# Score halves in two banks, and look-ups and node products spread over other groups of a tile

### What does this kernel compute?

```python
# graph layer: messages of the edges, summed at their target, then per node
agg = segment_sum(messages, dst)
u = mish(concatenate([xn, agg]) @ W3 + b3)
x = x + layernorm(xn + u @ W4 + b4) * gamma + beta          # xn: layernorm of x
# memory layer, 8 heads, 2 x 256 keys, 8 picks a head
f = layernorm(x)
q = (f @ Wq + bq).reshape(-1, 8, 128)
s1, s2 = q[..., :64] @ keys[:, 0].T, q[..., 64:] @ keys[:, 1].T   # per head, 256 scores each
# top 8 of each half, the 64 sums of pairs, top 8 of those: 64 indices a node
inner = einsum("bd,bhkd->bhk", f, w_down[indices])
vals = relu(inner) * softmax(scores)
out = x + einsum("bhk,bhkd->bd", vals, w_up[indices])
```

### What does the change do?

The two score halves of a head are written to two banks, with no wait between them. Look-ups of two heads stand in groups one, three, four and five (they stood in two to five), and group two has the node products alone. Parts of a group's weighted products stand between a producer and its consumer. Both node banks become one, and the queries of two heads lie in one bank. Fillers (matmuls whose result is not used) go from 12 to 2 and from 6 to 3.

```diff
--- before.py
+++ after.py
@@ -411,7 +411,7 @@
         mvy, at = carve(at, R, 2)
         lvy, at = carve(at, R, 2)
         Work = namedtuple("Work", "A MU XN aT xT MX y xf st mv lv px pt")
-        steady = Work(A, MU, XN, aT, xnT3, MX, x2n, xfn, sty, mvy, lvy, banks[3], banks[2])
+        steady = Work(A, MU, XN, aT, xnT3, MX, x2n, xfn, sty, mvy, lvy, banks[3], banks[3])
         second = steady._replace(px=banks[0], pt=banks[1])
         junk, at = carve(at, R, 2, D)
         dg, at = carve(at, R, DSLOTS, 128)
@@ -461,10 +461,18 @@
         comb = small(D)
         FIN = 11
         HH = HEADS // 2
-
-
-        q_bank = (banks[7], banks[4])
-        s_bank = banks[5:7]
+        LOOK_AT = {0: 0, 2: 2, 3: 4, 4: 6}
+
+
+        q_bank = banks[7]
+        q_bank0 = (banks[3], banks[7])
+        s_bank = (banks[5:7], (banks[2], banks[4]))
+
+        def query_out(tq, h):
+
+            if static(tq) and tq == 0:
+                return q_bank0[h % 2][:, 0:R]
+            return q_bank[:, 128 * (h % 2):128 * (h % 2) + R]
         by_chunk = lambda bank: bank[:, :].rearrange("p (k r) -> p k r", k=KC)[:, :, 0:R]
 
 
@@ -599,14 +607,14 @@
 
                 def look_up_head(tq, h):
                     q = tq * HEADS + h
-                    act.wait_ge(f_q, q + 1)
+                    act.wait_ge(f_q, q + 1 if static(tq) and tq == 0 else q + 2 - h % 2)
                     need(act, f_s, 2 * (q - 1))
-                    act.activation(qh[:, h % 2, 0:R], q_bank[h % 2][:, 0:R], ACT.Identity,
+                    act.activation(qh[:, h % 2, 0:R], query_out(tq, h), ACT.Identity,
                                    bias=bqc[:, h:h + 1]).then_inc(f_qs, 1)
 
                 def transposed(tq):
                     act.wait_ge(f_T, tq + 1)
-                    act.activation(xqT[:, :, 0:R], by_chunk(banks[4]), ACT.Copy).then_inc(f_xT, 1)
+                    act.activation(xqT[:, :, 0:R], by_chunk(q_bank), ACT.Copy).then_inc(f_xT, 1)
 
                 def keep_xf(tq, s, w=steady):
                     act.wait_ge(m_xf, tq + 1)
@@ -620,10 +628,6 @@
                 def exps(n, lo=0, hi=HEADS):
                     act.wait_ge(f_fin, n * FIN + 2)
                     act.activation(ex[:, lo:hi], ex[:, lo:hi], ACT.Exp).then_inc(f_e, 1)
-
-                def node_first(u):
-                    node_xn(u)
-                    node_agg(u)
 
                 node_xn(0, first)
                 node_xn(1, second)
@@ -652,14 +656,31 @@
 
                 def tile(s, i, look, node):
                     t = 2 * i + s
+
+                    def diagonal(j):
+                        act.wait_ge(f_in, t * PICKS + j + 1)
+                        if not static(t) or t * PICKS + j >= DSLOTS:
+                            act.wait_ge(f_pe, t * PICKS + j - DSLOTS + 1)
+                        act.activation(dg[:, j % DSLOTS, 0:R], ident[0:R, 0:R], ACT.Relu,
+                                       scale=inner[:, s, j:j + 1]).then_inc(f_dg, 1)
+
                     for h in range(HEADS):
-                        if look and h == 1:
+                        if look and h == 0:
                             transposed(t + 1)
                         if node and h == 1:
-                            node_first(t + 2)
-                        if look and 1 <= h <= 4:
-                            look_up_head(t + 1, 2 * h - 2)
-                            look_up_head(t + 1, 2 * h - 1)
+                            node_agg(t + 2)
+                        if node and h == 4:
+                            node_h(t + 2)
+                        if look and h == 6:
+                            exps(t + 2)
+                        ahead = 4 if h < 2 else 2
+                        for j in range(h * TOPK, h * TOPK + ahead):
+                            diagonal(j)
+                        if node and h == 1:
+                            node_xn(t + 2)
+                        if look and h in LOOK_AT:
+                            look_up_head(t + 1, LOOK_AT[h])
+                            look_up_head(t + 1, LOOK_AT[h] + 1)
                         if look and h == 2:
                             keep_xf(t + 1, 1 - s)
                         if look and h == 4:
@@ -669,18 +690,10 @@
                                 node_exp(t + 2)
                             if h == 3:
                                 node_log(t + 2)
-                            if h == 4:
-                                node_h(t + 2)
                             if h in (6, 7):
                                 node_norm(t + 2, h - 6)
-                        if look and h == 6:
-                            exps(t + 2)
-                        for j in range(h * TOPK, (h + 1) * TOPK):
-                            act.wait_ge(f_in, t * PICKS + j + 1)
-                            if not static(t) or t * PICKS + j >= DSLOTS:
-                                act.wait_ge(f_pe, t * PICKS + j - DSLOTS + 1)
-                            act.activation(dg[:, j % DSLOTS, 0:R], ident[0:R, 0:R], ACT.Relu,
-                                           scale=inner[:, s, j:j + 1]).then_inc(f_dg, 1)
+                        for j in range(h * TOPK + ahead, (h + 1) * TOPK):
+                            diagonal(j)
                 run_tiles(act, tile)
 
         def nodes_dve(dve):
@@ -737,10 +750,10 @@
                     q = tq * HEADS + h
                     wait_alone(dve, f_s, 2 * q + 2)
                     for a in range(2):
-                        sc = s_bank[h % 2][0:R, NKEYS * a:NKEYS * (a + 1)]
+                        sc = s_bank[h % 2][a][0:R, 0:NKEYS]
                         dve.max(out=top[:, h, a, :], in_=sc).then_inc(f_m, 1)
                     for a in range(2):
-                        sc = s_bank[h % 2][0:R, NKEYS * a:NKEYS * (a + 1)]
+                        sc = s_bank[h % 2][a][0:R, 0:NKEYS]
                         wait_alone(dve, f_m, 2 * q + a + 1)
                         last = dve.max_index(topi[:, h, a, :], top[:, h, a, :], sc)
                     last.then_inc(f_top, 1)
@@ -863,12 +876,13 @@
 
                 def node_Tx(u, w=steady):
                     rows_landed(pe, u)
-                    free(pe, m_y1, u)
+                    if not static(u) or u >= 2:
+                        pe.wait_ge(m_aT, u + 1)
                     transposes(w.px, w.XN[:, 0, :]).then_inc(m_Tx, 1)
 
                 def node_T(u, w=steady):
                     pe.wait_ge(m_ag, u + 1)
-                    free(pe, m_hT, u)
+                    free(pe, m_y1, u)
                     transposes(w.pt, w.A[:, 0, :]).then_inc(m_T, 1)
 
                 def node_w3x(u, w=steady):
@@ -880,6 +894,7 @@
                     products(w.px, w.aT, w3a, first=False).then_inc(m_3, 1)
 
                 def node_T2(u, w=steady):
+                    pe.wait_ge(m_x, u + 1)
                     pe.wait_ge(m_h, u + 1)
                     transposes(w.pt, w.MX).then_inc(m_T2, 1)
 
@@ -892,14 +907,19 @@
                 def transposed(tq, w=steady):
                     pe.wait_ge(m_xf, tq + 1)
                     need(pe, f_qs, tq * HEADS)
-                    transposes(banks[4], w.xf).then_inc(f_T, 1)
+                    transposes(q_bank, w.xf).then_inc(f_T, 1)
 
                 def queries(tq, h):
                     q = tq * HEADS + h
                     pe.wait_ge(f_xT, tq + 1)
-                    need(pe, f_qs, q - 1)
+                    if static(tq) and tq == 0:
+                        need(pe, f_qs, q - 1)
+                        if h % 2 == 0:
+                            pe.wait_ge(m_y1, 1)
+                    else:
+                        pe.wait_ge(f_qs, q - h % 2)
                     for k in range(KC):
-                        last = pe.matmul(q_bank[h % 2][:, 0:R], wq[:, k, 128 * h:128 * (h + 1)], xqT[:, k, 0:R],
+                        last = pe.matmul(query_out(tq, h), wq[:, k, 128 * h:128 * (h + 1)], xqT[:, k, 0:R],
                                          start=(k == 0), stop=(k == KC - 1))
                     last.then_inc(f_q, 1)
 
@@ -909,9 +929,7 @@
                     need(pe, f_top, q - 1)
                     for a in range(2):
                         half = slice(HALF * a, HALF * (a + 1))
-                        if a:
-                            pe.wait_ge(f_s, 2 * q + 1)
-                        pe.matmul(s_bank[h % 2][0:R, NKEYS * a:NKEYS * (a + 1)], qh[half, h % 2, 0:R],
+                        pe.matmul(s_bank[h % 2][a][0:R, 0:NKEYS], qh[half, h % 2, 0:R],
                                          keys[half, NKEYS * h:NKEYS * (h + 1)], start=True, stop=True).then_inc(f_s, 1)
 
                 def keep_clock(n):
@@ -924,7 +942,7 @@
                 node_Tx(1, second)
                 node_w3x(0, first)
                 node_w3x(1, second)
-                keep_clock(12)
+                keep_clock(2)
                 node_T(0, first)
                 node_T(1, second)
                 node_w3(0, first)
@@ -933,7 +951,7 @@
                 node_w4(0, first)
```

(41 more changed lines are left out.)

### What does the profiler show before the change?

One profiled execution on the slowest core, in us unless ns is written; L12 is line 12 of the kernel. 1 busy time (PEld: TensorE's weight loads), 2 busy tenths in 40 slices (PEclk: granted clock), 3 DMA queues, 4 the chain that ended last, 5 costly groups with the idle time before them and its releaser, 6 DMA issues.

```text
span 1966.8 us, 26542 instructions
## 1 busy us (share of the span) xinstructions
PE 1769.2 (90%) x5230; PEld 814.0 (41%) x5230; DVE 1432.6 (73%) x3470; ACT 1088.9 (55%) x1769; POOL 1352.8 (69%) x1180
## 2 busy tenths in 40 slices
PE   7859999999999999999869998989798979898887
PEld 3324444444444444444335454535353435344321
DVE  2167888888788888887376878787778777878854
ACT  2167999999999999998213333333333333333322
POOL 2066888888888888886146577767676767676775
PEclk9979999999999999999979999999999989999899
DMA  8396888888888888887259799989898989898997
GB/s 302 124 309 126 168 168 169 168 171 170 169 168 169 169 170 172 168 168 139 43 224 372 294 396 368 398 322 405 334 390 315 399 340 382 312 400 318 391 394 311
DMA packets 175543, 515.09 MB, mean 262 GB/s; under 512 B 21871, under 2 KB 33006, under 8 KB 175312
## 3 DMA queue, kind: packets, MB, share of 16 engines
q0 software_dynamic: 144992, 473.51, 77.5%
q1 hardware_dynamic: 28032, 36.13, 5.3%
q10 hardware_dynamic: 2416, 4.46, 0.7%
HBM read 453.77 MB, written 60.23 MB: 261 GB/s over the span
## 4 chain that ended last, share of the span: by engine, by line
PE 53%; DVE 14%; issue 13%; ACT 7%; DMA 5%; POOL 2%; SPq 1%; DVEq 0%; ACTq 0%; POOLq 0%
PE bank L968 17%; PE bank L1174 15%; PE bank L859 5%; PE bank L1167 4%; ACT wide L1061 4%; PE bank L902 4%; PE bank L914 4%; DMA wide<-in_w_du,w 3%; DVE wide L1090 3%; PE bank L1151 3%; DVE wide L1129 3%; POOL wide L556 2%; DVE wide L835 2%; ACT wide L1072 1%; DMA wide<-in_ea_t 1%
## 5 line engine op out<-in xcount | busy, mean ns | idle before, releaser
L556 POOL DMA_INDIRECT wide<-in_w_du,w x620 | 656.3, 1058 | 325.3 <-issue 139.2
L968 PE MATMUL bank<-wide 128*128 128x512 f32 x1240 | 590.9, 626 | 91.3 <-ACT wide L682 87.3
L1174 PE MATMUL bank<-w,wide 128*128 128x512 f32 x1344 | 614.5, 600 | 0.0
L835 DVE SCALAR_TENSOR_TENSOR wide<-wide,w 128x512 f32<-128x512 f32 x620 | 435.8, 750 | 99.1 <-DMA wide<-in_w_du,w 89.3
L968 PEld LDWEIGHTS bank<-wide 128*128 128x128 f32 x1240 | 237.3, 199 | 432.8 <-issue 232.8
L682 ACT ACTIVATE wide<-ident,w 128x128 f32<-128x128 f32 x640 | 232.6, 398 | 318.9 <-DVE wide L835 305.9
L1174 PEld LDWEIGHTS bank<-w,wide 128*128 128x128 f32 x1344 | 242.8, 191 | 304.8 <-issue 304.6
L1032 POOL DMA_INDIRECT agg_d<-wide x168 | 287.0, 1708 | 66.0 <-issue 26.5
L1018 POOL DMA_INDIRECT wide<-P_d,wide x168 | 201.2, 1197 | 126.0 <-DVE wide L1104 75.8
L1129 DVE SCALAR_TENSOR_TENSOR wide<-wide 128x1024 f32<-128x1024 f32 (+1 forms) x172 | 206.5, 1200 | 61.9 <-ACT wide L1061 61.5
L1058 ACT ACTIVATE wide<-wide 128x1024 f32<-128x1024 f32 (+1 forms) x172 | 177.5, 1032 | 92.3 <-DVE wide L1090 85.9
(11 more groups left out here) (108 smaller groups left out, 1551.6 us busy)
## 6 DMA issues: line engine op xcount, KB each, us to landing
wide<-in_w_du,w POOLq DMA_INDIRECT x620, 6.9
agg_d<-wide POOLq DMA_DIRECT2D x22, 256.0 KB, 10.6
wide<-in_ea_t SPq DMA_DIRECT2D x84, 64.0 KB, 3.2
wide<-in_x SPq DMA_DIRECT2D x20, 256.0 KB, 6.8
wide<-agg_d SPq DMA_DIRECT2D x20, 256.0 KB, 7.8
w1a<-in_W SPq DMA_DIRECT2D x4, 1024.0 KB, 11.1
wide<-P_d,wide POOLq DMA_INDIRECT x168, 4.3
wide<-Q_d,wide POOLq DMA_INDIRECT x168, 3.8
```

The source lines that it names most:

```text
L556: pool.indirect_dma_start(out=ring[k], out_offset=None, in_=w_du, in_offset=bass.IndirectOffsetOnAxis(ap=idx[:, s, j:j + 1], axis=0), boun ...
L835: dve.scalar_tensor_tensor(junk[:, j % 2, :], ring[j % RING][:, 0:D], prob[:, s, h, k:k + 1], xc[:, s, :], ALU.mult, ALU.mult, accum_out=i ...
L968: pe.matmul(banks[s][0:R, :], dg[:, j % DSLOTS, 0:R], ring[j % RING][:, D:2 * D], start=(j == 0), stop=(j == PICKS - 1)).then_inc(f_pe, 1)
L1174: last = pe.matmul(Wb[t % 2][0:R, :], hT[:, t % 2, k, 0:R], w2[:, k, :], start=(k == 0), stop=(k == KC - 1))
```

### How long did it take before?

| | before |
|---|---|
| median time | 1969.33 us |
| profiled execution, its time | 1970.19 us |
| its span | 1966.8 us |
| TensorE (PE) busy | 1769.2 us, 90% |
| VectorE (DVE) busy | 1432.6 us, 73% |
| GpSimd (POOL) busy | 1352.8 us, 69% |
| ScalarE (ACT) busy | 1088.9 us, 55% |
| chain that ended last | PE 53%, DVE 14%, issue 13%, ACT 7%, DMA 5% |

### Faster or slower?

Run time went down by 1.4%.

The kernel after takes 1940.37 us (median of 4 runs, 1938.92 to 1941.04), the kernel before 1967.59 us in the same comparison: ratio 0.9863, 95% interval 0.9842 to 0.9885, 27.2 us less. The profiled execution of the kernel after has a span of 1938.8 us against 1966.8.

What follows compares the result with a forecast made beforehand. TensorE was taken as the tightest engine, but lumpily, busy 88.7 of 96.15 us a tile. About 3.5 us a tile, 31 us for nine, plus 3 us in the start-up gave 1935 us, range 1903 to 1962.

Steps and rivals of the forecast that it cites:

- The saving on scores: Score halves in the node tiles: dropping the wait between them saves 2.5 us a tile, up to 6 us if side by side.
- 3 us of TensorE's 7.0 us pause and part of GpSimd's wait would go: Node tiles: spreading the look-up lump saves 3 us of TensorE's 7.0 us waiting for diagonals and part of GpSimd's wait.
- GpSimd could make a tile in about 78 us, TensorE in about 84: Node tiles: the time each engine could reach for one tile, about 78 us for GpSimd and about 84 for TensorE.
- Two waits of 1.1 us for the first diagonals of groups one and two: Groups one and two of a tile: first diagonals stand behind an uncovered copy, costing about 1.1 us, twice a tile.
- The merged banks are hidden behind products: Node transposes of a tile: they share one bank, hidden behind two products; no cost was counted.
- Start-up, 3 us: Start-up: thirteen of eighteen fillers go, about 11 us of TensorE, but it mostly waits for others, so 3 us saved.
- The net of about 3.5 us a tile: Node tiles: 2.5 + 3 - 2.2 = 3.3 us, with some overlap about 3.5 us a tile, 31 us for nine.
- The rival: Node tiles: more TensorE-ScalarE meetings and group six's selection cost 5 us against 2.5 saved, about 1990 us; slower 0.08.

### Why the time was right and the sum behind it was not

The forecast was 1935 us with a range of 1903 to 1962; 1940.37 us came, 27.2 us less than before where 34 were expected. That the two lie so close is luck: errors in the sum cancelled. In the spans of the profiled executions, 28.0 us apart, the start-up gave 10.5 us where 3 were counted, and the tiles 17.5 where 31 were.

**The main cause is that the two score halves of a head run side by side on TensorE, with no wait between them.** Two heads take 1.13 us of it instead of 2.37. With the wait between the halves put back and all else kept, the kernel took 1978.55 us: the halves side by side are worth 38.2 us, more than the whole gain, and the rest of the change together costs about 10 us. With the look-ups in their old places they were worth 37.3 us (1950.53 against 1987.87). That it pays so well fits the profile before, where TensorE was busy in 88.7 of the 96.2 us of a tile, more than any other engine: 82% of the 46.6 us by which its scores differ reach the end.

- *The saving on scores, 2.5 us a tile with some overlap on top.* The mechanism was right, the size was not. By the estimate of 0.22 us for a record of 256 columns, which comes from fillers, removing only the wait would leave 1.75 us for the eight records of two heads. They took 1.13 us, so most of the overlap that was named as an upper bound came true. That is 5.0 us a tile by these lengths and 4.5 by busy time (9.03 against 4.54 us in one tile of each kernel), and with the start-up's eight heads 46.5 us of busy time in all. By the same estimate the handover and the overlap have about equal parts in it, 0.62 us each for two heads; no run separates them. The Trainium skill, "TensorEngine Tiling (Array Packing)", Key Properties, says that tiles of the array load and multiply independently; by it the two halves of 64 rows could run in parallel, and the trace agrees with 1.13 us for work that would take 1.75 in a row by that estimate. Its Restrictions and Gotchas say that different row tiles write to different PSUM banks; the two banks of the change fit that, and no run here put both halves into one bank without the wait.
- *3 us of TensorE's 7.0 us pause and part of GpSimd's wait would go.* This step failed. GpSimd did wait less for TensorE (10.3 us in a tile against 18.2) and VectorE less for scores (6.0 against 10.7), but TensorE's pause grew from 6.3 to about 8.1 us. Between the last scores of a tile and the restart VectorE needs the same time, 23.7 us before and 24.0 after (from 1461.18 to 1484.89 and from 1532.53 to 1556.51), for look-up, node sums, eight inner products and the selection of picks. What TensorE has to do meanwhile shrank: 16 weighted products stood behind the node's last products, now 14, since two of group five were pulled ahead of the scores; two products are 1.8 us. The other runs agree: the pause is 6.3 to 6.6 us in most tiles with the old places, and 8.05 with the new places and the wait between the halves put back. With the selection made 2.5 us longer the kernel took 1963.23 us, 22.9 us more, so the pause is part of every tile's period.
- *GpSimd could make a tile in about 78 us, TensorE in about 84.* The 78 takes all of GpSimd's 18.2 us for waiting that could go, but 15 of those 17 waits are gaps of about 0.30 us, which also stand between fetches that wait for nothing. A fetch starts every 1.31 us (1.00 us busy, 0.30 between), so 64 of them take at least 84 us, an estimate from the trace. The 84 for TensorE is worked out from no row; after the change it was busy for 82.9 us of a tile. So after the change GpSimd seems to have no more room than TensorE; no run here tested what a faster fetch would give.
- *Two waits of 1.1 us for the first diagonals of groups one and two.* Right: 0.98 us each, in nearly every tile.
- *The merged banks are hidden behind products.* True in the new places only, and the forecast looked at the node transposes alone. The queries share a bank too, and with the old places TensorE waited 18.1 us in all for copies. The new places hide these waits and add 12.3 us of waiting for diagonals; altogether they are worth about 10 us (1940.37 against 1950.53). With the old places and the wait between the halves put back, what was left of the change (merged banks, second score bank, fewer fillers) made the kernel about 19 us slower than before; how much of that is the banks alone is not shown.
- *Start-up, 3 us.* The size fits the fillers, the only thing it was counted for: with them put back the first weighted product starts 3.6 us later, and the kernel took 1944.55 us, which the intervals don't tell from 1940.37. What the sum left out is that the start-up's own eight heads gain as well. With the wait between the halves put back the first weighted product starts 5.8 us later (1019.32 against 1013.49). Together these are 9.4 of the 10.5 us by which it starts earlier than before.
- *The net of about 3.5 us a tile.* The period fell by 2.2 us (96.2 to 94.0, over seven periods). In the one tile of each kernel that was read it fell by 2.7: TensorE's work by 5.8 us, 4.5 of them scores by busy time, while its idle time rose by 3.0, which is 2.0 for the two waits and 2.0 for the pause less about 1.0 of smaller gaps. What made the rest of its work shorter is not taken apart.
- *The rival: slower, by TensorE and ScalarE meeting more often and by the selection, 5 us a tile against what is saved.* It did not come true as a whole, and its price was too high. With the wait between the halves put back, the rest of the change made the kernel 9.9 us slower than before, at a period of 98.1 us against 96.2, so 1.9 us a tile and not 5. The new waits for diagonals are a part of it, but the new places as such gave more than they cost, as said above.

### What carries over to other kernels?

A semaphore wait between two half-height matmuls can cost twice: the handover, and the chance that they run side by side in separate banks. Here the two together were worth 38 us on the busiest engine, the new places about 10. When banks are merged to make room, look for the reader that must now wait for two writers, and put independent products between. Before pulling work ahead of a hand-over, count what is left for the engine to do during the partner's longest chain. And before counting an engine's waits as room, set apart the gaps that stand between its instructions anyway.

### What was not expected of the hardware?

Two heads' scores, eight records of 256 columns with 64 rows, took 1.13 us at a granted clock of 1.00 (2.4 GHz). That is 65% of the 1.75 us that they would take in a row at 0.22 us each, an estimate from fillers; the records themselves stayed near 0.41 us. So by that estimate the two halves side by side gave about 1.55 times, not twice, the pace, and against the form with the wait between them 2.1 times.
